# First attention: four batches of probabilities normalised by one tensor_tensor with broadcast reciprocals

## The edit

Four tensor_scalar operations of 128x128, each with a per-partition scalar from `rsum`, become one tensor_tensor of 128x512 whose second operand is the four reciprocals, each broadcast over 128 columns. The semaphores and the order stay. It is done 64 times.

```diff
                 def normalize(h):
                     for j in range(2):
                         sums = rsum[:, h % 2, QUAD * j:QUAD * (j + 1)]
+                        part = prob[:, h % 2, half(j)].rearrange("p (b k) -> p b k", b=QUAD)
                         dve.wait_ge(s_exp, nth(2 * GH, g, 2 * h + j))
                         dve.reciprocal(sums, sums).then_inc(s_rsum, 1)
                         dve.wait_ge(s_rsum, nth(4 * GH, g, 4 * h + 2 * j))
                         dve.tensor_tensor(sums, sums, M.rowany[:, QUAD * j:QUAD * (j + 1)], ALU.mult).then_inc(s_rsum, 1)
                         dve.wait_ge(s_rsum, nth(4 * GH, g, 4 * h + 2 * j + 1))
-                        for b in range(QUAD * j, QUAD * (j + 1)):
-                            last = dve.tensor_scalar(prob[:, h % 2, tile(b)], prob[:, h % 2, tile(b)],
-                                                     rsum[:, h % 2, b:b + 1], None, ALU.mult)
-                        last.then_inc(s_prob, 1)
+                        dve.tensor_tensor(part, part, sums.unsqueeze(2).broadcast_to([P, QUAD, S]),
+                                          ALU.mult).then_inc(s_prob, 1)
```

## The computation

```python
h_q = (x @ w_q.T).reshape(b, lq, H, DH)                    # b = 8, lq = lk = 128, H = 32, DH = 128
h_k = (key_value_states @ w_k.T).reshape(b, lk, H, DH)
h_v = (key_value_states @ w_v.T).reshape(b, lk, H, DH)
score = jnp.einsum('bqhd,bkhd->bhqk', h_q, h_k) + position_bias[None]
score = jnp.where(m, score, -jnp.inf)
score = jax.nn.softmax(score, axis=-1)
score = jnp.where(m, score, 0.0)
attn = jnp.einsum('bhqk,bkhd->bqhd', score, h_v).reshape(b, lq, H * DH)
out = attn @ w_out.T
```

## Where the time went without the edit

| | before |
|---|---|
| time, median of 3 (lowest, highest) | 1613.89 us (1612.61, 1617.62) |
| span of the profiled execution | 1611.1 us |
| TensorE matmul busy | 1498.7 us (93%) |
| VectorE busy | 1193.7 us (74%) |
| ScalarE busy | 838.8 us (52%) |
| GpSimd busy | 449.8 us (28%) |

### One profiled run, no edit

The page is one execution under the profiler, slowest core; times in us unless marked ns, Lnnn a source line. Parts: engine busy times, 40 slices in busy tenths (PEclk is TensorE's granted clock), DMA queues, the critical chain, the costliest instruction groups (busy, mean ns, idle before and its releaser), DMA issues. The chain is left out here.

```text
span 1611.1 us, 25958 instructions
## 1 busy us (share of the span) xinstructions
PE 1498.7 (93%) x7452; PEld 1232.2 (76%) x7484; DVE 1193.7 (74%) x2342; ACT 838.8 (52%) x1949; POOL 449.8 (28%) x425
## 2 busy tenths in 40 slices
PE   4879999999999999999999996999988999699999
PEld 3657887878878888878788885888767788477777
DVE  7588788798888888887997977222554886878843
ACT  5276475575665664764755754231324897133221
POOL 4322332333143243223332420000015554033300
PEclk8899999999999999999999997999999999899999
DMA  4411310301212112103003103120003442133201
GB/s 166 175 38 41 99 46 20 111 33 61 70 52 77 41 46 85 54 25 111 33 27 104 39 7 111 59 76 1 1 9 105 101 97 62 42 112 101 64 14 40
DMA packets 72637, 102.91 MB, mean 64 GB/s; under 512 B 13648, under 2 KB 39632, under 8 KB 72528
## 3 DMA queue, kind: packets, MB, share of 16 engines
q1 hardware_dynamic: 63920, 84.73, 17.0%
q0 software_dynamic: 2560, 8.39, 1.8%
q10 hardware_dynamic: 6080, 8.98, 1.5%
HBM read 86.15 MB, written 13.83 MB: 62 GB/s over the span
## 5 line engine op out<-in xcount | busy, mean ns | idle before, releaser
L202 DVE SCALAR_TENSOR_TENSOR ncode<-nsign,ncode 128x512 f32<-128x512 bf16 (+1 forms) x462 | 373.5, 808 | 60.7 <-ACT nsign L640 29.8
L640 ACT ACTIVATE nsign<-nnorm 128x512 bf16<-128x512 f32 x480 | 285.2, 626 | 69.2 <-DVE ncode L202 62.1
L1624 PE MATMUL pj<-xT_hi,wT_hi 128*128 128x512 f32 x352 | 142.6, 405 | 15.2 <-DVE wT_lo L1528 7.9
L582 POOL CAST qk_hi<-raw_qk 128x512 fp32r<-128x512 f32 x64 | 47.9, 748 | 383.7 <-PE pj L818 369.7
L1626 PE MATMUL pj<-xT_hi,wT_lo 128*128 128x512 f32 x352 | 139.6, 396 | 0.0
L1625 PE MATMUL pj<-xT_lo,wT_hi 128*128 128x512 f32 x352 | 139.1, 395 | 0.0
L648 ACT ACTIVATE prob<-prob,nmax 128x128 f32<-128x128 f32 x256 | 99.3, 389 | 52.1 <-DVE nmax L745 52.1
L816 PE MATMUL pj<-cT_hi,qk_hi 128*128 128x512 f32 x264 | 111.0, 420 | 0.2 <-ACT V L612 0.2
L771 DVE SCALAR_TENSOR_TENSOR acc<-pj,tg,acc 128x512 f32<-128x512 f32 x128 | 93.3, 745 | 21.7 <-PE pj L818 21.7
L816 PE MATMUL pj<-v_hi,cT_hi 128*128 128x512 f32 x256 | 102.7, 401 | 6.5 <-ACT V L612 6.5
L816 PE MATMUL pj<-xT_hi,qk_hi 128*128 128x512 f32 x264 | 105.1, 398 | 2.5 <-POOLq L592 1.8
(11 more groups left out here) (216 smaller groups left out, 3598.3 us busy)
## 6 DMA issues: line engine op xcount, KB each, us to landing
raw_qk<-in_wqk SPq DMA_DIRECT2D x32, 512.0 KB, 4.3
nraw<-in_nf_src POOLq DMA_DIRECT2D x32, 256.0 KB, 4.1
raw_o<-in_wo SPq DMA_DIRECT2D x32, 256.0 KB, 2.7
raw_v<-in_wv SPq DMA_DIRECT2D x32, 256.0 KB, 4.1
nf_dq<-nraw ACTq DMA_DIRECT2D x32, 256.0 KB, 2.2
raw<-nf_dq SPq DMA_DIRECT2D x32, 256.0 KB, 3.2
raw_first<-in_gq SPq DMA_DIRECT2D x18, 256.0 KB, 2.7
k1d_hi<-k_dram SPq DMA_DIRECT2D x32, 128.0 KB, 2.8
```

Source lines behind the costliest of these rows:

```text
L202: return dve.scalar_tensor_tensor(code, sign, float(NF4_CODE[k + 1]), code, op0=ALU.min, op1=ALU.max)
L582: pool.tensor_copy(dst, src).then_inc(s_whi, 1)
L640: act.activation(nsign[:, k % 4, :], nnorm[:, c % 2, :], ACT.Sign, bias=-nf4_threshold(lev)).then_inc(s_nsign, 1)
L1624: pe.matmul(bank, hi, M.xT_hi[:, k, half(j)], start=(k == 0), stop=False)
```

## Expected

The prediction took TensorE to set the time in the first attention. Its terms, 12 us of waits and 4 us of clock, sum to 16 us: 1613.9 - 16 = 1598 us, range 1591 to 1608.

## On the chip

Faster: a run takes 1.0% less time than it did.

| | before | after |
|---|---|---|
| time, median of 5 each (lowest, highest) | 1617.01 us (1612.61, 1618.63) | 1598.3 us (1597.98, 1601.79) |
| ratio after to before, 95% interval | | 0.9896 (0.988 to 0.9913) |
| span of the profiled execution | 1611.1 us | 1600.1 us |
| VectorE busy in the loop: L757 | 78.9 us | 47.1 us |
| last transposition of probabilities (L863, now L862) starts at | 956.1 us | 940.3 us |

The kernel is 1.0% faster, about 17 us. The two profiled executions differ by 11.0 us only, but the loop of the first attention ends 15.8 us earlier; behind it the profiled execution of before needed 655.0 us (1611.1 - 956.1) and that of after 659.8 us.

The account below looks back on a forecast made before the run.

Parts of the forecast that it names:

- Where the gain would lie: First attention's 64 quads: VectorE saves about 0.6 us each, mostly off the critical path; the quad colliding with GpSimd counts.
- What GpSimd does: First attention: GpSimd's weight splitting, not plain arithmetic, stretches a quad from 0.87 to 3.26 us and makes TensorE wait.
- The wait, 12 us predicted: TensorE's wait for normalised probabilities, before L863's transposes: from 2.0 to 0.5 us per group, eight groups, 12 us in all.
- The clock, 4 us predicted: Granted clock behind TensorE's waits: 0.55 over 3 us, costing 1.35 us; at most 9 us lost, 4 coming back.
- The other side: tensor_tensor slows GpSimd's weight splits, TensorE's waits only move: about 1614 us, or 1619; within 0.3% 0.11, slower 0.03.
- The base: Whole kernel's time before the change, 1613.9 us, from which the predicted gain of 16 us was subtracted.

## Looking back

### Why the prediction was right, and where its terms were off

**The main cause.** A quad is the normalisation of four batches: four VectorE instructions before, one after. In the first attention TensorE is nearly full, and the wait that comes back in every group of four heads is the one for normalised probabilities. In each group the quads of head 1 run beside GpSimd's splitting of weights. Each of four instructions that starts just behind one of GpSimd's is held until that one ends, which happened once or twice in a quad; one large instruction can be held only once, and in the changed kernel the first one started ahead of GpSimd's long instruction in every group and was not held at all. The first quad of head 1 took 2.2 to 3.4 us before and 0.69 us after, the second 0.87 and 1.05 us. TensorE's waits fell from 16.1 to 7.6 us, and behind them its clock no longer dropped. The loop ended 15.8 us earlier, and the kernel took 0.9896 of its time (0.988 to 0.9913).

**Where the gain would lie: right, and shown.** I had said that the saving is mostly off the critical path and that the quad that collides with GpSimd counts. With head 1 alone left in the old form, three quarters of the quads were changed and VectorE's time for the normalisation fell from 78.9 to 71.7 us; the kernel took 1619.3 us, ratio 1.0024: no gain. With head 1 alone changed it took 1606.4 us, ratio 0.9936. I had taken 0.91 us for the large instruction from the nearest row; it took 0.74 us on average.

**What GpSimd does: right for the long quads, not for the whole wait.** With all instructions as before and GpSimd's split merely delayed until head 1 was normalised, every tensor_scalar took its 0.28 us, where up to 1.42 us had been seen, and the kernel took 1608.8 us, ratio 0.995. But TensorE's waits did not fall to 5 us or less, as I then expected: they summed to 15.8 us, against 16.1, now mostly for head 2, whose quads took an undisturbed 0.87 us. I had said that the cause of the waits is not plain arithmetic. That was too strong: the length of the undisturbed quad is a part of the wait as well.

**Why one instruction is better: left open in the prediction, and first explained wrongly.** After the result I held that the form matters, tensor_scalar being held up and tensor_tensor much less. Four small tensor_tensor were as slow as four tensor_scalar (a quad of up to 3.5 us, 1619.4 us), and one large tensor_scalar, which scaled all four batches by the first one's reciprocal, was fastest of all (median 0.49 us, 1591.2 us). Against GpSimd it is the number: each instruction can meet one of GpSimd's and then ends only after it, as the first of four did at 465.13 us, behind a GpSimd instruction that ended at 465.04. The Trainium skill, "SBUF — State Buffer", section "Who interferes with whom", says that VectorE and GpSimd share a pair of ports, that tensor_scalar can enter a mode that takes this pair, that whoever issues first then holds the pair for its whole instruction while the other is blocked, and that a VectorE instruction with two SBUF inputs contends as well when GpSimd reads. The traces agree: 1.27 us for an instruction of 0.28 us, and four tensor_tensor held just like four tensor_scalar. The form still counts through its length: the large tensor_scalar is 0.21 us shorter than the large tensor_tensor, and with it TensorE waited 1.6 us instead of 7.6 and the loop ended 9.3 us earlier.

**The order of the two engines, which I had not considered.** With head 1 alone changed, in one group the large instruction started 0.07 us behind GpSimd's instead of ahead of it; it took 1.74 us, and TensorE waited 2.08 and 0.36 us, no less than before the change. In the changed kernel this happened in no group. No run holds that order fixed, so how much of the 15.8 us hangs on it stays open.

**The wait, 12 us predicted: 8.5 us measured (16.1 - 7.6).** I let the first quad end before TensorE comes and gave the second one a wait of about 0.5 us. Waits of 0.6 us in head 1 were there, but I had not counted head 2, whose second quad makes TensorE wait another 0.3 us in each of the eight groups (8 x 0.32 = 2.5 of the 7.6 us). That wait did not exist before, although the same quad took 1.95 us there against 0.69 us now: TensorE, late already from head 1, came to it later. It shows how such waits queue: with head 1 alone changed the loop won 9.9 us, with heads 1 and 2 changed 14.9, with all four 15.8. I had also not seen that the 128x4 product ahead of the quad meets GpSimd too; it rose from 224 to 412 ns on average.

**The clock, 4 us predicted: about 6 us measured.** In the 10 us behind the waits the granted clock was 0.83 to 0.86 in five of eight groups before, 8.1 us lost, and 1.00 in all groups after, with 1.8 us lost elsewhere in the first group. The two errors cancel, which is luck: 8.5 + 6.3 = 14.8 us of the 15.8 by which the loop is shorter, against 16 in the prediction. I had allowed for groups without a drop; there were three of eight. Which ones drop does not follow from the waits alone: all four groups with waits of 1.6 to 1.8 and 0.54 us did, and one of the four with about 0.4 and 1.45 us. That the clock is a term of its own is seen where GpSimd was delayed: TensorE's waits summed to 15.8 us, as before, but in 25 pieces of at most 1.2 us; the clock stayed at 1.00 from 200 us on, and the loop was 6.0 us shorter.

**The other side, waits that only move to GpSimd's work: not seen.** The tensor_tensor does take turns with GpSimd, as that rival said: GpSimd's `qk_lo`, the low part of a split weight, rose from 1.41 to 1.56 us on average. But no projection waited for the weights.

**The base.** The time before was 1613.9 us in three runs and 1617.0 in five; the predicted 1598 rested on the lower one. Measured from 1617 the 16 us would have given 1601, still within the range. That 1598 and the measured 1598.3 us agree so closely is in part luck: the base was 3 us low and the gain, 1.0% or about 17 us, a little larger than 16.

Open: heads 1 and 2 alone gave a ratio of 0.9922 (0.9899 to 0.9945), all heads 0.9896. Whether heads 0 and 3 add anything beyond the 0.9 us of the trace is not settled.

### What to carry to other kernels

Where VectorE and GpSimd work side by side, count the instructions on the critical stretch before their elements: four small ones were held once or twice and took 2.0 to 3.5 us instead of 0.9, in either form, and one large one at most once. Look also at which engine starts first: the large one took 0.69 us ahead of GpSimd's long instruction and 1.74 us behind one. Then count the length of the one instruction, as 0.21 us less in each took another 6.0 us off TensorE's waits. Ask of each quad which engine waits behind it; 48 of 64 gave nothing here. When a wait is taken away, look for the next one in line, and count the clock that may be lost behind a long wait.

### What the runs showed of the hardware

- One tensor_scalar of 128x512 takes 486 ns in the median, four of 128x128 0.87 us, one tensor_tensor of 128x512 692 ns, four of 128x128 0.90 us, all in f32 and undisturbed. The Trainium skill, "VectorE: DVE Perf Modes", section "The TRN2 errata", gives (N + 151)/0.96 ns for an f32 tensor_tensor, 691 ns at N = 512: the trace agrees.
- One tensor_tensor of 128x512 took 1.05 us when it started 0.11 us behind a GpSimd cast of 0.61 us, and 1.74 us when it started 0.07 us behind a GpSimd subtraction of 1.26 us. Where it started 0.13 us ahead of a subtraction, that one took 1.72 us instead of 1.29.
- A product of 128x4 elements, 0.16 us when undisturbed, took 0.53 and 0.89 us beside GpSimd. Small operands do not spare an instruction the hold-up.
- In the kernel before, TensorE waited 1.6 to 1.8 us and then 0.54 us in four of eight groups, and the 10 us behind showed 0.83 to 0.86 of the granted clock in all four; behind about 0.4 and 1.45 us they did in one group of four. With head 1 alone left in the old form, six of eight groups with 1.6 to 2.2 and 0.54 us were followed by 0.83 to 0.86 and two by 1.00; with head 1 alone changed, 0.65 and 1.21 us were followed by 0.84, but 2.08 and 0.36 us by 1.00. In the kernel with waits of at most 1.2 us no such drop was seen from 200 us on.
